# Expert attention: gate bias in the weights, mix on GpSimd, tail product in portions, weighted sums copied by ScalarE and masked by GpSimd

### What does this kernel compute?

```python
def _L1_ffn_ref(x, hl_w, hl_b, wq, wk, wv, gate_w, gate_b, ...):
    sx = jnp.einsum('bsh,ndh->bnsd', x, hl_w) + hl_b[None, :, None, :]
    pad = sx == 0
    q = jnp.einsum('bnsd,neod->bneso', sx, wq)
    ...
    scores = jnp.einsum('bnesd,bntd->bnest', q, k) * d ** 0.5 + causal
    att = jax.nn.softmax(scores, axis=-1)
    qkv = jnp.einsum('bnest,bntd->bnesd', att, v)
    qkv = jnp.where(pad[:, :, None], 0.0, qkv)
    out = jnp.transpose(qkv, (0, 1, 3, 2, 4)).reshape(b, nh, s, ne * d)
    gs = jax.nn.softmax(jnp.einsum('bnsf,nef->bnse', out, gate_w) + gate_b[None, :, None, :], axis=-1)
    mixed = jnp.einsum('bnsed,bnse->bnsd', out.reshape(b, nh, s, ne, d), gs)
    hn = layernorm(mixed + resid, ln_g, ln_b)
    ...
    hx = jax.nn.relu(jnp.where(pm, 0.0, fx @ fc1_w.T + fc1_b))
    hx = jnp.where(pm, 0.0, hx @ fc2_w.T + fc2_b)
    hx = layernorm(hx + fx, fnorm_g, fnorm_b)
    ...
```

### Which lines change?

The gate's bias becomes a row of the gate's weights: it stands in the row that is multiplied by the first expert's sum of probabilities, which the later division takes out again, so VectorE's addition goes and the gate has five steps there instead of six. `outputs` is parted: ScalarE copies `ps_o` to `oT`, then GpSimd multiplies `oT` by the mask `live` in place. The sum over the four experts becomes two additions on GpSimd in place of a reduction on VectorE. The hidden layer's mask runs in two halves, and the product behind it in three portions in three steps. Some steps of the lists move by one. The core of the diff goes through the step lists, TensorE, ScalarE, VectorE, GpSimd and the weights, in this order.

```diff
-SLOT_ITEMS = {1: ("m", 1), 5: ("r", 1), 17: ("r", 0), 19: ("m", 0)}
+SLOT_ITEMS = {1: ("m", 1), 6: ("r", 1), 17: ("r", 0), 19: ("m", 0)}
...
-               (2, 3): ("fxT", 0), (2, 7): ("f1", 0), (2, 9): ("f1", 1), (2, 13): ("f2", 0), (2, 15): ("q", 2),
+               (2, 3): ("fxT", 0), (2, 7): ("f1", 0), (2, 8): ("f1", 1), (2, 12): ("f2", 0), (2, 13): ("f2", 1),
+               (2, 14): ("f2", 2), (2, 16): ("q", 2),
...
-GATE_AT = (12, 13, 14, 15, 18, 19)
+GATE_AT = (12, 13, 14, 18, 19)
...
+HIDDEN_AT = ((2, 8), (2, 10))
+F2_TILES = ((0, 1, 2, 3), (4, 5), (6, 7))
...
                 if kb == 0:
-                    wait(pe, "o_sb", 2 * g + c)
+                    wait(pe, "o_out", 2 * g + c)
...
                 elif kind == "f2":
-                    wait(pe, "f1_live", b + 1)
-                    for t in range(NT):
+                    wait(pe, "f1_live", 2 * b + (1 if j == 0 else 2))
+                    for t in F2_TILES[j]:
...
+            def outputs(g, c):
+
+                wait(act, "pv_mm", NSTEP * g + (4 if c == 0 else NSTEP))
+                wait(act, "r_mm", 2 * (g - 1) + c + 1)
+                nc.scalar.copy(oT[:, c, :], ps_o[:, :]).then_inc(s["o_out"], 1)
...
                         probabilities(g, p)
+                        if p == 10:
+                            outputs(g, 0)
+                        elif p == 2 and not (first and n == 0):
+                            outputs(g - 1, 1)
...
-            def outputs(g, n, c, image):
-
-                wait(dve, "pv_mm", NSTEP * g + (4 if c == 0 else NSTEP))
-                wait(dve, f"live{n % 2}", 64 * (2 * image + n // 2 + 1))
-                wait(dve, "r_mm", 2 * (g - 1) + c + 1)
-                nc.vector.tensor_tensor(oT[:, c, :], ps_o[:, :], live[n][:, 512 * c:512 * c + 512],
-                                        ALU.mult).then_inc(s["o_sb"], 1)
...
-                    bias = tw.fw("gate_b", lo=NE * n, n=NE).unsqueeze(1).to_broadcast([P, NT, NE])
-                    nc.vector.tensor_tensor(lg[:, 0], lg[:, 0], bias, ALU.add).then_inc(s["g_bias"], 1)
...
-            def gate_mix(g, n, b):
-
-                wait(dve, "g_w", g + 1)
-                if n == 0:
-                    wait(dve, "n_cent", 2 * b - 1)
-                nc.vector.reduce_sum(mix[:, :, n, :], weighed[:, :, :, :].rearrange("p t e f -> p t f e"),
-                                     axis=AX_X).then_inc(s["g_mix"], 1)
...
-            def live_hidden(b):
-                wait(dve, "f1_sb", 2 * b + 2)
-                nc.vector.scalar_tensor_tensor(hx[0:64, :], fT[:, :], 0.0, hx[0:64, :], ALU.not_equal,
+            def live_hidden(b, j):
+                wait(dve, "f1_sb", 2 * b + j + 1)
+                part = hx[0:64, 512 * j:512 * j + 512]
+                nc.vector.scalar_tensor_tensor(part, fT[:, 512 * j:512 * j + 512], 0.0, part, ALU.not_equal,
                                                ALU.mult).then_inc(s["f1_live"], 1)
...
-                        if p == 10:
-                            outputs(g, n, 0, b)
...
-                        if p == 2 and head_before:
-                            outputs(g - 1, (n - 1) % NH, 1, b if n else b - 1)
...
-                            if p == 7:
+                            if p == 8:
                                 gate_inverse(g - 1, (n - 1) % NH)
...
-                            elif p == 22:
-                                gate_mix(g - 1, (n - 1) % NH, b)
...
+            def live_outputs(g, n, c, image):
+
+                wait(pool, "o_out", 2 * g + c + 1)
+                wait(pool, f"live{n % 2}", 64 * (2 * image + n // 2 + 1))
+                nc.gpsimd.tensor_tensor(oT[:, c, :], oT[:, c, :], live[n][:, 512 * c:512 * c + 512], ALU.mult
+                                        ).then_inc(s["o_sb"], 1)
...
+            def gate_pairs(g):
+
+                wait(pool, "g_w", g + 1)
+                nc.gpsimd.tensor_tensor(weighed[:, :, 0:2, :], weighed[:, :, 0:2, :], weighed[:, :, 2:4, :], ALU.add
+                                        ).then_inc(s["g_two"], 1)
+
+            def gate_mix(g, n, b):
+
+                wait(pool, "g_two", g + 1)
+                if n == 0:
+                    wait(pool, "n_cent", 2 * b - 1)
+                nc.gpsimd.tensor_tensor(mix[:, :, n, :], weighed[:, :, 0, :], weighed[:, :, 1, :], ALU.add
+                                        ).then_inc(s["g_mix"], 1)
...
+                        if p == 11:
+                            live_outputs(g, n, 0, b)
+                        elif p == 2 and head_before:
+                            live_outputs(g - 1, (n - 1) % NH, 1, b if n else b - 1)
...
-                            if p == 9:
+                            if p == 10:
                                 gate_products(g - 1, (n - 1) % NH)
...
+                            elif p == 21:
+                                gate_pairs(g - 1)
+                            elif p == 22:
+                                gate_mix(g - 1, (n - 1) % NH, b)
...
+            put("gate", np.asarray(x["L1_ffn_gate_b"][n, e]).reshape(1, 1), lo=84 * n + 68 + NE * e, row=DH)
```

More of the change, by code:

```diff
@@ L48 @@
 F_WEIGHTS, F_COLS = columns(
-    [("gate", 128, NH * 84), ("gate_b", 128, NH * NE),
+    [("gate", 128, NH * 84),
      ("ln_g", 128, D), ("ln_b", 128, D), ("fc1", 64, 128), ("fc1_b", 64, 1), ("fc2", 65, 64),
@@ L1493, in causal_heads @@
     names = ("x_mm x_hi x_lo s1_mm s2_mm pv_mm k_mm q_mm s_mm m_mm r_mm v_mm fxT_mm f1_mm f2_mm foT_mm fg_mm "
-             "s1_max k_lo q_lo s_sb m_cols o_sb y_sb fg_sub "
+             "s1_max k_lo q_lo s_sb m_cols o_out o_sb y_sb fg_sub "
              "s2_exp s2_mask k_hi q_hi m_sb r_sb v_sb fxT_sb f1_sb foT_sb "
              "q_in0 q_in1 k_in0 k_in1 live0 live1 m_in0 m_in1 k_one stored consts_v "
-             "g_inv g_mul g_sum g_bias g_max g_sub g_exp g_z g_rz g_cf g_cfz g_w g_mix g_res "
+             "g_inv g_mul g_sum g_max g_sub g_exp g_z g_rz g_cf g_cfz g_w g_two g_mix g_res "
              "n_sum n_mean n_cent n_sq n_var n_eps n_root n_out n_g n_b f1_live y_add "
@@ L1534, in read @@
             wait(engine, "f1_sb", 2 * (b - 1) + j + 1)
-        elif kind == "f2":
+        elif kind == "f2" and j == 2:
             wait(engine, "y_sb", b)
@@ L1710, in tail @@
                 elif kind == "f2":
-                    wait(pe, "f1_live", b + 1)
-                    for t in range(NT):
+                    wait(pe, "f1_live", 2 * b + (1 if j == 0 else 2))
+                    for t in F2_TILES[j]:
                         last = nc.tensor.matmul(ps_m[:, D * t:D * t + D], hx[:, P * t:P * t + P], tw.fw("fc2"),
                                                 start=True, stop=True)
-                    last.then_inc(s["f2_mm"], 1)
+                    if j == 2:
+                        last.then_inc(s["f2_mm"], 1)
                 elif kind == "foT":
@@ L1823, in _ @@
             values(g, NH - 1, NSTEP - 1)
-            for item in [("r", 1), ("fxT", 0), ("f1", 0), ("f1", 1), ("f2", 0), ("foT", 0), ("fg", 0), ("fg", 1), ("fg", 2)]:
+            for item in [("r", 1), ("fxT", 0), ("f1", 0), ("f1", 1), ("f2", 0), ("f2", 1), ("f2", 2), ("foT", 0), ("fg", 0), ("fg", 1), ("fg", 2)]:
                 read(pe, *prev)
@@ L1933, in _ @@
             body(B - 1, False, True)
+            outputs(NH * B - 1, 1)
             token_rows(NH * B - 1, NH - 1, 1)
@@ L2015, in gate_step @@
                     wait(dve, "g_sum", g + 1)
-                    bias = tw.fw("gate_b", lo=NE * n, n=NE).unsqueeze(1).to_broadcast([P, NT, NE])
-                    nc.vector.tensor_tensor(lg[:, 0], lg[:, 0], bias, ALU.add).then_inc(s["g_bias"], 1)
+                    nc.vector.reduce_max(gz[:, 0, :], lg[:, 0], axis=AX_X).then_inc(s["g_max"], 1)
                 elif k == 2:
-                    wait(dve, "g_bias", g + 1)
-                    nc.vector.reduce_max(gz[:, 0, :], lg[:, 0], axis=AX_X).then_inc(s["g_max"], 1)
-                elif k == 3:
                     wait(dve, "g_max", g + 1)
@@ L2024, in gate_step @@
                                             ).then_inc(s["g_sub"], 1)
-                elif k == 4:
+                elif k == 3:
                     wait(dve, "g_exp", g + 1)
@@ L2146, in body @@
                                 norm_step(mixed, 2 * (b - 1), MIXED_AT.index((n, p)))
-                            elif (n, p) == (2, 11):
-                                live_hidden(b - 1)
+                            elif (n, p) in HIDDEN_AT:
+                                live_hidden(b - 1, HIDDEN_AT.index((n, p)))
                             elif (n, p) in OUT_AT:
@@ L2162, in _ @@
             g, b = NH * B - 1, B - 1
-            outputs(g, NH - 1, 1, b)
             gate_inverse(g, NH - 1)
@@ L2166, in _ @@
                 gate_step(g, NH - 1, k)
-            gate_mix(g, NH - 1, b)
             wait(dve, "g_res", NH * B)
@@ L2170, in _ @@
                 norm_step(mixed, 2 * b, k)
-            live_hidden(b)
+            live_hidden(b, 0)
```

(5 more changed lines are left out.)

### What did one profiled run look like?

One profiled execution on the slowest core, in us unless ns is written; L12 is line 12 of the kernel. 1 busy time (PEld: TensorE's weight loads), 2 busy tenths in 40 slices (PEclk: granted clock), 3 DMA queues, 4 the chain that ended last, 5 costly groups with the idle time before them and its releaser, 6 DMA issues.

```text
span 4144.1 us, 65981 instructions
## 1 busy us (share of the span) xinstructions
PE 3700.4 (89%) x25468; PEld 1979.4 (48%) x25468; DVE 2609.5 (63%) x4041; ACT 2007.2 (48%) x2844; POOL 1275.3 (31%) x1912
## 2 busy tenths in 40 slices
PE   8878788868999985999999999999999999999994
PEld 5367444435555543444444444444444444444442
DVE  0165454544455535788887777776888787787762
ACT  0133344432333331666665655654666665665542
POOL 0022111110111101244444434433444444444435
PEclk9855799978999995899997889986999997997866
DMA  6300000000000001222221121221222122121200
GB/s 242 123 0 0 1 0 0 0 0 0 1 0 0 0 8 28 38 40 42 40 42 34 35 38 36 38 42 29 40 42 41 32 39 42 34 41 36 42 14 6
DMA packets 64240, 131.29 MB, mean 32 GB/s; under 512 B 38233, under 2 KB 38361, under 8 KB 61913
## 3 DMA queue, kind: packets, MB, share of 16 engines
q1 hardware_dynamic: 63979, 127.73, 14.2%
HBM read 38.48 MB, written 4.19 MB: 10 GB/s over the span
## 4 chain that ended last, share of the span: by engine, by line
PE 41%; DVE 10%; ACT 6%; issue 3%; POOL 1%; SPq 0%; DMA 0%; POOLq 0%; DVEq 0%
PE exp_ps_o L1660 13%; PE exp_ring L1644 10%; PE exp_ring L1621 7%; DVE exp_neg_max L1954 6%; ACT exp_probs L1838 4%; PE exp_ps_m L1691 3%; PE exp_ring L1633 3%; PE exp_ps_m L1747 1%; PE exp_ps_m L1675 1%; PE exp_ps_m L1713 1%; PE exp_ps_m L1683 1%; PE exp_ps_m L1708 1%; ACT exp_fT L1873 1%; PE exp_ps_m L1723 1%; DVE exp_q_lo L1991 1%
## 5 line engine op out<-in xcount | busy, mean ns | idle before, releaser
L1954 DVE TENSOR_REDUCE exp_neg_max<-exp_ring 128x2 f32<-128x1024 f32 (+3 forms) x1536 | 1452.1, 954 | 439.8 <-PE exp_ring L1633 294.5
L1838 ACT ACTIVATE exp_probs<-exp_ring 128x1024 f32<-128x1024 f32 (+3 forms) x1536 | 1227.9, 809 | 797.2 <-PE exp_ring L1644 788.0
L2191 POOL TENSOR_SCALAR_AFFINE_SELECT exp_probs<-exp_probs 128x256 f32<-128x256 f32 x1024 | 417.9, 409 | 1397.6 <-ACT exp_probs L1838 1394.1
L1644 PE MATMUL exp_ring<-exp_q,exp_k 49*128 49x512 f32 (+3 forms) x3072 | 765.1, 474 | 42.3 <-DVE exp_neg_max L1954 34.6
L1660 PE MATMUL exp_ps_o<-exp_probs,exp_v 128*32 128x512 f32 (+3 forms) x6144 | 737.4, 555 | 3.8 <-POOL exp_probs L2191 3.0
L1621 PE MATMUL exp_ring<-exp_k,exp_q 48*128 48x512 f32 (+3 forms) x3072 | 643.9, 404 | 93.5 <-ACT exp_probs L1838 69.8
L1644 PEld LDWEIGHTS exp_ring<-exp_q,exp_k 49*128 49x128 f32 x3072 | 329.1, 200 | 683.2 <-DVE exp_neg_max L1954 353.8
L1621 PEld LDWEIGHTS exp_ring<-exp_k,exp_q 48*128 48x128 f32 x3072 | 334.5, 207 | 197.1 <-ACT exp_probs L1838 123.0
L1633 PE MATMUL exp_ring<-exp_masks 64*128 64x128 bf16 x4096 | 329.6, 237 | 0.0
L1198 DVE TENSOR_REDUCE att_neg_max<-att_ps_s 128x1 f32<-128x1024 f32 x128 | 156.4, 1222 | 139.2 <-PE att_ps_s L1036 138.3
L1060 PE MATMUL att_ps_o<-att_probs,att_v 128*65 128x512 f32 x512 | 237.8, 592 | 0.0
(11 more groups left out here) (300 smaller groups left out, 5002.9 us busy)
## 6 DMA issues: line engine op xcount, KB each, us to landing
tok_x<-x SPq DMA_DIRECT2D x16, 2176.0 KB, 8.5
exp_q<-exp_q_hi SPq DMA_DIRECT2D x512, 64.0 KB, 2.3
exp_k<-exp_k_hi SPq DMA_DIRECT2D x128, 128.0 KB, 2.4
exp_q<-exp_q_lo SPq DMA_DIRECT2D x256, 64.0 KB, 2.3
exp_k<-exp_k_lo SPq DMA_DIRECT2D x128, 64.0 KB, 2.4
exp_live<-exp_sees SPq DMA_DIRECT2D x256, 32.0 KB, 2.0
exp_q<-exp_m_rows SPq DMA_DIRECT2D x256, 4.0 KB
out<-exp_o SPq DMA_DIRECT2D x16, 256.0 KB, 2.5
```

Source lines behind the costliest of these rows:

```text
L1644: last = nc.tensor.matmul(slot[:, e, 0:w], k_in[n][64 * e:64 * e + 49, P * kb:P * kb + P], q_in[n][j][64 * e:64 * e + 49, q0:q0 + w], star ...
L1838: nc.scalar.activation(probs[:, step % 3, 2 * j:2 * j + 2, 0:w], ring[(2 * p) % 3][:, :, 0:w], ACT.Exp, scale=float(DH) ** 0.5).then_inc(s ...
L1954: nc.vector.tensor_reduce(neg_max[:, c, 2 * j:2 * j + 2, qb], ring[(2 * p + 1) % 3][:, :, 0:w], axis=AX_X, op=ALU.max, negate=True).then_i ...
L2191: nc.gpsimd.affine_select(block, block, pattern=[[0, 2], [1, P]], base=0, channel_multiplier=-1, compare_op=ALU.is_ge, fill=zero).then_inc ...
```

### How fast was the old version?

| what | kernel before |
|---|---|
| median of three runs | 4120.77 us (4101.38 to 4142.91) |
| the profiled execution, its own time | 4145.77 us |
| its span | 4144.1 us |
| mean granted TensorE clock | 0.864 |
| busy: TensorE, VectorE, ScalarE, GpSimd | 3700.4, 2609.5, 2007.2, 1275.3 us |

### What happened to the run time?

Change in run time: +3.1%.

| what | kernel after |
|---|---|
| median of four runs | 4254.03 us (4217.95 to 4328.97); the kernel before beside it 4119.48 us |
| ratio to the kernel before | 1.0312, 95% interval 1.0227 to 1.0397 |
| the profiled execution, its own time | 4217.95 us |
| its span | 4216.3 us |
| mean granted TensorE clock | 0.864 |

The change made the kernel 3.1% slower. Medians take all runs and ratios leave disturbed ones out, so the two can differ by up to a per cent. The profiled execution is the fastest of its kernel: it lies 72 us over the profiled one of before, the median 135 us over its median.

A forecast was written before the change was run, and what follows sets the result against it. TensorE was taken as the nearest bound. Copies +25, shorter waits for maxima -23, delays behind them -25 and the tail -8 gave -31 us, cut to about -21 for clock: 4,100 us, range 4,045 to 4,150.

The forecast's parts named there:

- TensorE is the nearest bound, so a lighter VectorE pays little: Whole kernel: TensorE busy 34.86 of 36 us at full clock; lighter VectorE pays only there, where TensorE stands still.
- the two thirds that I had counted: TensorE's waits for VectorE's maxima: two thirds of the 35 us were to go, a gain of 23 us.
- 25 us for delays behind the mix: Delays behind the waits for maxima, the mix falling just before a head's last maxima: 0.4 us a head, 25 us gained.
- Halving the hidden mask and cutting the tail product in three frees 8 us: The tail of each image: halved mask and product in three portions free perhaps 0.5 us an image, 8 us.
- The copies cost 25 us: ScalarE's chain of exponentials: it inherits the wait for value products, 0.2 us for each of 128 copies, 25 us more.
- the strongest way to a slower kernel: ScalarE's copies delay each following exponential by 0.56 us, 72 us, half the gain lost: about 4,165 us; over 1% slower: 0.13.
- The named danger: The same case: ScalarE's copies hold back each following exponential by their whole 0.56 us, 72 us in all.
- A fuller TensorE is granted less clock: Whole kernel: a fuller TensorE likely gets less clock, so two thirds of -31 us were kept, about -21 us.

### Why was the prediction wrong?

The measured time lies over the range, 4254.03 us where 4,100 with 4,045 to 4,150 was forecast: slower than the kernel before, where a little faster had been forecast. The main cause is the tail's new list of steps in the third head of each image: the first layer's halves in neighbouring steps, the second layer's product in three portions in three steps, and a query projection in the step right ahead of the token rows. Put alone into the kernel before it made it 2.6% slower (4242.73 us, ratio 1.0258, interval 1.0168 to 1.0348); with it taken out, the whole rest of the change was within its uncertainty of the kernel before (4130.84 us, ratio 1.0038, interval 0.9986 to 1.0089).

**TensorE is the nearest bound, so a lighter VectorE pays little.** Right. TensorE's waits for the row maxima fell from 34.6 to 16.8 us in the trace, by half and not by the two thirds that I had counted, and copies, mix and bias together did not make the kernel faster (4130.84 us, ratio 1.0038). I had also counted 25 us for delays behind the mix. No run took the mix alone, but mix and bias on top of the copies gave 4130.84 us where the copies alone gave 4126.22, so this gain did not show.

**Halving the hidden mask and cutting the tail product in three frees 8 us.** This is the step that failed. I priced the operations and looked only at the wait that the cut would shorten. I did not read the new list for neighbours. All this work shares one PSUM bank, and each item waits until ScalarE or VectorE has read the one before; two items in neighbouring steps can turn that reading into a stop. In the traces TensorE stood still for 1.14 us ahead of a query tile, because ScalarE read the first layer's second half just before the exponential that the tile needed, and for 0.90 us ahead of the token rows, for the projection. In place of -8 us the tail cost about 4119 x 0.0258 = 106 us.

**Why short stops cost so much.** TensorE's idle time in the stretch of the heads grew by 22 us with the tail alone (from 127 to 149 us) and by 16 us where the tail joined the rest (from 162 to 178), 1 to 1.4 us for each image. The rest is the clock. In one pair of third heads that ran alike up to step 7, the kernel before stayed at the full 2.4 GHz and took 34.94 us; with the new tail TensorE stopped for 1.16 us, the granted clock fell to 1.2 GHz for a time, and the head took 40.02 us. Some 1.2 GHz showed in ten of the sixteen third heads of the kernel before and in fifteen with the tail alone. Over all heads the tail's steps added 226 us at 1.2 GHz to the kernel before and 190 us to the rest of the change, worth 113 and 95 us by an estimate that counts this time half. All runs bear it out: with the tail alone the median run was 101 us longer, but its length times its granted clock, an estimate of the length at full clock, only 14 us; where the tail joined the rest it was 127 us longer, and the estimate 4 us shorter. That the tail's steps bring the low clock is shown by these pairs of kernels; what rule the chip follows in lowering it is not. The low clock also came in the fourth and the next first head, where no step had been changed: with the tail alone they took 38.75 and 44.61 us in place of 36.52 and 41.65. Of its 226 us more at 1.2 GHz, 61 lay in the third heads themselves, 82 in the fourth and 125 in the first, while the second had 43 less.

**No single move carries it.** With the projection back in step 15 the changed kernel took 4151.16 us (ratio to the kernel before 1.0061, interval 1.0002 to 1.0120); with the first layer's second half back in step 9, 4173.38 us (1.0145, interval 1.0086 to 1.0204). The first undoes four fifths of the 3.1%, the second about half, so they do not add. The projection moved to step 16 in the kernel before, and nothing else, cost nothing that could be told from zero (0.9926, interval 0.9827 to 1.0025). The three portions were not tried without their neighbours, and their own share is open.

**The copies cost 25 us, and their worst case was the strongest way to a slower kernel.** The mechanism was right: TensorE's waits for the exponentials rose by 40 us with the copies alone and by 62 us in the whole change, more than the 25, and the estimate of the length at full clock by some 60 us. So this term was too small by half or more. But the kernel with the copies alone took 4126.22 us, ratio 0.9973 (0.9921 to 1.0025). The waiting was given back by the clock: 414 us of the heads at 1.2 GHz in place of 554 in the profiles, and a median granted clock over all runs of 0.882 in place of 0.865. The named danger was real and was not the cause.

**A fuller TensorE is granted less clock.** I used this to cut a gain by a third, and no row stood behind it. The copies alone fit it: TensorE was busy for less of the stretch (2229 of 2389 us, before 2274 of 2401) and got more clock. The tail does not: TensorE stood still for longer and got less, a median granted clock of 0.8465 over the four runs with the tail alone against 0.865 over the 25 of the kernel before. How full an engine is does not settle its clock in this kernel.

The Trainium skill, on its page "TensorE: Matmul & The Clock Gate", section "Part 1: The HAM clock gate (the "warmup" mystery)", says that the gate knows two states, 1.2 and 2.4 GHz, that the low one is the default, and that activity releases it. The clock records of this case hold these two levels alone. But one stretch of the kernel after, from 2030 to 2040 us, had TensorE busy for 10.00 of 10.00 us at a granted clock of 0.50, so here the low clock went on although the view shows no idle time in it, and the measurement decides.

### What carries over to other kernels?

When work is cut into portions and put into the gaps of a list, read the new list for neighbours: which items share a buffer, who has to read it between them, and what that reader has to do next. A gap that looks free on the engine that issues the work may be none on the engine that empties the buffer. And price a stop of TensorE by the clock too: where the granted clock already changes in the profile, put each part of a change into the kernel alone and compare clock and time together.

### What did the runs show of the hardware that was not expected?

Waiting and clock traded places. With the copies on ScalarE alone the stretch of the heads would have been 58 us longer at full clock, but it had 140 us less at 1.2 GHz, and the time stayed. With the projection back in step 15 the profiled execution of the changed kernel had only 246 us at 1.2 GHz, but it was the fastest of ten. Over all ten the granted clock was 0.8805 in the median, against 0.865 in the kernel before, and the median time was still not shorter, since the waits were the longest of all: length times granted clock was 3,654 us, against 3,576.

The low clock needed no long stop. In the kernel before no single idle time of TensorE in the stretch of the heads was longer than 0.90 us, and still 554 of its 2401 us were at 1.2 GHz; in the changed kernel none was longer than 1.15 us. It also went on through busy stretches: from 3910.68 us on, the kernel before ran 78.50 us at a granted clock of 0.50 with TensorE busy for 76.72.
